# Sums over keys by half chunk, and the routing steps placed anew in the tile loop

### What is the reference?

```python
# x: (8, 1024, 128); 16 experts, top 2
q, k, v = (x @ w.T + b for w, b in ((w_q, b_q), (w_k, b_k), (w_v, b_v)))
attn = softmax(q @ k.T * scaling)
x = layernorm(x + (attn @ v) @ w_out.T + b_out)
probs = softmax(x @ Wr + br)
topk_w, topk_idx = top_k(probs, 2)
topk_w = topk_w / clip(sum(topk_w), 1e-9)
h = gelu(layernorm(x @ W1[e] + b1[e]) * g1[e] + be1[e])
y = sum over the two experts e of topk_w * (h @ W2[e] + b2[e])
x = layernorm(x + y)
```

### Which lines change?

The sums over the keys of a chunk are made in two halves of two tiles (256 columns) each: the first half in steps 2 and 3 of the chunk itself, the second in steps 0 and 1 of the next, each half copied by itself. Attention rows, statistics, picks, ranks and row numbers of a chunk go to other steps; `summed` gets a second buffer; setup products go to the first two tiles instead of the first four. GpSimd's residuals, low parts and scales go behind both scatters of an older chunk, and more of the scatters of s = 1 lie in the loop. `sum_bank` and `out_bank` give the last chunk banks that are free by then. The core of the diff:

```diff
 
+        def sum_bank(C, a):
+
+            return turned[:, 0, 0:HW] if C == A and a == 1 else value_sum[:, a * HW:(a + 1) * HW]
+
         def out_bank(C, a):
-            if C == B and a == 1:
-                return scores[0][:, 0, :]
-            if C == A:
-                return scores[1][:, a, :]
-            return work[:]
+            return scores[a][:, 0, :] if C == A else work[:]
         def rank_bank(C):
-            return scores[0][:, 1, :] if C in (B - 1, B) else work[:]
+            return scores[0][:, 1, :] if C == B else work[:]
...
             low_inputs(0)
             residual(0)
             residual(1)
-            for C in range(B):
-                if C % 2 == 0:
-                    low_inputs(C // 2 + 1)
-                scale(C)
-                if C:
-                    addresses(C - 1)
-                    scatter(C - 1, 0)
-                if 1 <= C < B - 1:
-                    scatter(C - 1, 1)
-                residual(C + 2)
-            scatter(B - 2, 1, range(0, 1))
-            scale(B)
-            addresses(B - 1)
-            scatter(B - 1, 0)
+            for C in range(1, CHUNKS):
+                if 3 <= C < A:
+                    addresses(C - 3)
+                    scatter(C - 3, 0)
+                    scatter(C - 3, 1)
+                if C < A:
+                    if C % 2:
+                        low_inputs((C + 1) // 2)
+                    residual(C + 1)
+                scale(C - 1)
+                if C >= B:
+                    addresses(C - 2)
+                    scatter(C - 2, 0)
+                    scatter(C - 2, 1, range(CHUNK if C == B else 2))
             scale(A)
-            addresses(B)
-            scatter(B, 0)
-            addresses(A)
-            scatter(A, 0)
-            scatter(B - 2, 1, range(1, CHUNK))
-            for C in (B - 1, B, A):
+            for C in (B, A):
+                addresses(C)
+                scatter(C, 0)
+            scatter(B - 1, 1, range(2, CHUNK))
+            for C in (B, A):
                 scatter(C, 1)
...
-            def weigh(C, r):
+            def weigh(C, a, h):
+
                 n, c = C // 2, C % 2
-                if r == 0:
-                    for h in range(2):
-                        pe.wait_ge(pT_ready[h], CHUNK * (C + 1))
+                dst, cols = sum_bank(C, a), slice(a * HW, (a + 1) * HW)
+                pe.wait_ge(pT_ready[h], CHUNK * C + HALF * (a + 1))
+                if h == 0:
+                    if C == 0 and a == 0:
+                        pe.wait_ge(setup_dve, SETUP_DVE)
+                    if C < A or a == 0:
+                        wait(pe, attnT_copied, 2 * C + a)
+                else:
                     pe.wait_ge(x_lo_ready, n + 1)
-                    if C == 0:
-                        pe.wait_ge(setup_dve, SETUP_DVE)
-                    wait(pe, attnT_copied, C)
-                for k in (2 * r, 2 * r + 1):
-                    h, i = k // KH, k % KH
-                    ends = dict(start=(k == 0), stop=(k == KT - 1))
+                for i in range(KH):
+                    ends = dict(start=(h == 0 and i == 0), stop=(h == 1 and i == KH - 1))
                     if h:
-                        mm = three_passes(value_sum[:], x_hi[n % 2][:, i, :], x_lo[n % 2][:, i, :],
-                                          pT[c][h][:, i, :], pT_lo[c][:, i, :], **ends)
+                        mm = three_passes(dst, x_hi[n % 2][:, i, :], x_lo[n % 2][:, i, :],
+                                          pT[c][h][:, i, cols], pT_lo[c][:, i, cols], **ends)
                     else:
-                        mm = pe.matmul(value_sum[:], x_tok[n][:, k, :], pT[c][h][:, i, :], **ends)
-                if r == 3:
+                        mm = pe.matmul(dst, x_tok[n][:, i, :], pT[c][h][:, i, cols], **ends)
+                if h:
                     mm.then_inc(values_ready, 1)
             def attend(C, a):
                 bank = out_bank(C, a)
-                pe.wait_ge(attnT_copied, C + 1)
+                pe.wait_ge(attnT_copied, 2 * C + a + 1)
...
                 if j in (1, 5):
-                    wait(pe, attn_taken, 2 * (C - 2) + 1)
-                elif j in (2, 6):
-                    wait(pe, attn_taken, 2 * (C - 2) + 2)
-                else:
+                    wait(pe, attn_taken, 2 * (C - 1) + 1)
+                elif j == 3:
+                    wait(pe, attn_taken, 2 * C)
+                project(n, i)
+
+            def route_step(n, j, C, projecting):
+                r, taken = j % CHUNK, PROJECTIONS * (n + 1)
+                if r == 0 and C >= 1:
                     wait(pe, rank_taken, C - 2)
-                project(n, i)
-
-            def route_step(n, j, C, projecting):
-                r = j % CHUNK
-                if r == 3 or C < 2:
-                    return
-                if projecting and j:
-                    pe.wait_ge(proj_taken, PROJECTIONS * (n + 1) + (j if j < 4 else j - 1))
-                elif r == 0:
-                    wait(pe, rank_taken, C - 3)
-                else:
-                    wait(pe, attn_taken, 2 * (C - 2) + r)
-                if r < 2 and C >= 2:
-                    attend(C - 2, r)
-                if r == 2 and C >= 3:
-                    rank_picks(C - 3)
+                    wait(pe, attn_taken, 2 * (C - 1))
+                    if projecting and j:
+                        pe.wait_ge(proj_taken, taken + 3)
+                    attend(C - 1, 0)
+                if r == 2 and C >= 1:
+                    if projecting:
+                        pe.wait_ge(proj_taken, taken + (2 if j < CHUNK else 5))
+                    else:
+                        pe.wait_ge(rank_taken, C - 1)
+                    attend(C - 1, 1)
+
+                if r == (3 if projecting else 1) and C >= 2:
+                    wait(pe, attn_taken, 2 * C if projecting else 2 * C - 1)
+                    if projecting and j < CHUNK:
+                        pe.wait_ge(proj_taken, taken + 3)
+                    rank_picks(C - 2)
+
+            def sum_step(C, r):
+
+                if r >= 2:
+                    weigh(C, 0, r - 2)
+                elif C:
+                    weigh(C - 1, 1, r)
             def batch(n):
                 projecting = n + 1 < NB
                 for j in range(TILES):
                     r = j % CHUNK
                     s, C = TILES * n + j, 2 * n + j // CHUNK
+                    last = s + 1 == NB * TILES
                     if j == TILES - 1 and projecting:
                         pe.wait_ge(proj_taken, PROJECTIONS * (n + 1) + 4)
-                    if s + 1 < NB * TILES:
+                    if not last:
                         score(s + 1)
+                    if n == 0 and j < 2:
+                        values_setup(2 * j)
                     if projecting:
                         project_step(n + 1, j, C)
                     turn(s)
-                    if C >= 1:
-                        weigh(C - 1, r)
-                    route_step(n, j, C, projecting)
-                    if n == 0 and j < 4:
-                        values_setup(j)
+                    if C == A:
+                        route_step(n, j, C, projecting)
+                        sum_step(C, r)
+                    else:
+                        sum_step(C, r)
+                        route_step(n, j, C, projecting)
+                    if n == 0 and j < 2:
+                        values_setup(2 * j + 1)
...
             for n in range(NB):
                 batch(n)
-            pe.wait_ge(rank_taken, B - 1)
-            attend(B, 0)
-            attend(B, 1)
-            weigh(A, 0)
-            weigh(A, 1)
-            rank_picks(B - 1)
-            weigh(A, 2)
-            weigh(A, 3)
             attend(A, 0)
+            weigh(A, 1, 0)
+            weigh(A, 1, 1)
+            rank_picks(B)
             attend(A, 1)
-            pe.wait_ge(rank_taken, B)
-            rank_picks(B)
...
-            def copy_values(C):
-                act.wait_ge(values_ready, C + 1)
-                wait(act, attn_ready, 2 * C)
-                act.copy(attnT[:], value_sum[:]).then_inc(attnT_copied, 1)
+            def copy_values(C, a):
+                act.wait_ge(values_ready, 2 * C + a + 1)
+                wait(act, attn_ready, 2 * C + a - 1)
+                act.copy(attnT[:, a * HW:(a + 1) * HW], sum_bank(C, a)).then_inc(attnT_copied, 1)
...
-            def route_step(C, r):
-                if r == 0 and C >= 3:
-                    exponent_of_logits(C - 3)
-                if r == 2 and C >= 2:
-                    normalise(C - 2)
-                if r == 3 and C >= 1:
-                    copy_values(C - 1)
             def batch(n):
                 projecting = n + 1 < NB
                 for j in range(TILES):
                     s = TILES * n + j
+                    C, r = s // CHUNK, s % CHUNK
+                    last = s + 1 == NB * TILES
                     if projecting and j in PROJECTION_AT:
```

(96 more changed lines are left out.)

### Where does the old version spend its time?

The page is one execution under the profiler, slowest core; times in us unless marked ns, Lnnn a source line. Parts: engine busy times, 40 slices in busy tenths (PEclk is TensorE's granted clock), DMA queues, the critical chain, the costliest instruction groups (busy, mean ns, idle before and its releaser), DMA issues.

```text
span 587.0 us, 12439 instructions
## 1 busy us (share of the span) xinstructions
PE 499.6 (85%) x3019; PEld 388.7 (66%) x3019; DVE 432.7 (74%) x2069; ACT 357.8 (61%) x868; POOL 354.9 (60%) x450
## 2 busy tenths in 40 slices
PE   8999999999999999999984579959998368888740
PEld 5877777777777778777763257747876256666530
DVE  5879788778887788888876357747877188888970
ACT  3757987567665766657652046646776257877740
POOL 1011157576566665766777776775777347767775
PEclk9999999999999999999997699989999769898855
DMA  5900000011001100010000565555431145555310
GB/s 171 276 12 1 1 18 30 29 37 33 20 24 39 38 25 23 29 39 32 29 29 29 138 150 141 152 149 139 110 95 52 41 127 148 139 147 144 107 45 0
DMA packets 54677, 43.85 MB, mean 75 GB/s; under 512 B 10825, under 2 KB 48409, under 8 KB 54608
## 3 DMA queue, kind: packets, MB, share of 16 engines
q1 hardware_dynamic: 44240, 25.44, 16.8%
q0 software_dynamic: 9216, 17.07, 8.9%
q10 hardware_dynamic: 1152, 0.54, 0.4%
HBM read 22.73 MB, written 22.35 MB: 77 GB/s over the span
## 4 chain that ended last, share of the span: by engine, by line
PE 52%; DVE 12%; SPq 11%; issue 10%; POOL 8%; DMA 3%; ACT 3%; POOLq 0%; ACTq 0%; DVEq 0%
PE value_sum L599 9%; PE turned L579 9%; POOL partial_rows L486 5%; SPq L346 5%; PE scores L499 5%; PE scores L501 4%; PE scores L500 4%; SPq L353 4%; PE work L608 2%; PE value_sum L501 2%; PE value_sum L499 2%; PE value_sum L500 2%; SPq L338 2%; DVE raw_max L1053 2%; DVE row_out L1339 2%
## 5 line engine op out<-in xcount | busy, mean ns | idle before, releaser
L446 POOL DMA_INDIRECT routed_rows<-x,place x128 | 125.7, 982 | 46.8 <-issue 33.7
L486 POOL DMA_INDIRECT out_dram<-row_out,row_in x80 | 78.7, 984 | 42.2 <-issue 25.1
L486 POOL DMA_INDIRECT partial_rows<-row_out,row_in x80 | 78.8, 984 | 31.0 <-issue 22.5
L1053 DVE TENSOR_REDUCE raw_max<-scores 128x1 f32<-128x1024 f32 x64 | 78.2, 1221 | 15.5 <-PE scores L501 14.9
L943 ACT ACTIVATE actT<-turned,g_cols 128x128 f32<-128x128 f32 x160 | 60.4, 457 | 41.6 <-PE turned L755 41.6
L825 ACT ACTIVATE probs<-scores,minus_max 128x1024 f32<-128x1024 f32 x64 | 72.1, 1127 | 9.6 <-DVE minus_max L1055 9.6
L579 PE MATMUL turned<-ident,probs 128*128 128x128 f32 x512 | 67.1, 274 | 2.7 <-ACT probs L825 2.5
L836 ACT COPY pT<-turned 128x512 f32<-128x512 f32 x64 | 37.4, 585 | 45.0 <-PE turned L579 45.0
L579 PEld LDWEIGHTS turned<-ident,probs 128*128 128x128 f32 x512 | 58.2, 141 | 10.0 <-ACT probs L825 5.1
L599 PE MATMUL value_sum<-pT,x_tok 128*128 128x512 f32 x128 | 60.2, 594 | 0.0
L499 PE MATMUL scores<-xT_hi,qT_hi 128*128 128x512 f32 x128 | 55.3, 432 | 0.2 <-DVE xT_lo L1005 0.2
(11 more groups left out here) (225 smaller groups left out, 1145.1 us busy)
## 6 DMA issues: line engine op xcount, KB each, us to landing
row_in<-routed_rows SPq DMA_DIRECT2D x160, 66.0 KB
partial_in<-partial_rows SPq DMA_DIRECT2D x80, 64.0 KB
x_tok<-in_L_attn_x_dram SPq DMA_DIRECT2D x8, 512.0 KB, 4.6
routed_rows<-x,place POOLq DMA_INDIRECT x128, 2.4
routed_rows<-pad_row SPq DMA_DIRECT2D x24, 66.0 KB
partial_rows<-row_out,row_in POOLq DMA_INDIRECT x80
out_dram<-row_out,row_in POOLq DMA_INDIRECT x80
partial_rows<-pad_row SPq DMA_DIRECT2D x16, 64.0 KB
```

What stands on the lines that cost most here:

```text
L446: pool.indirect_dma_start(routed[s], bass.IndirectOffsetOnAxis(ap=place[rows_buffer(C)][:, t, s:s + 1], axis=0), x1[rows_buffer(C)][:, t, ...
L486: pool.indirect_dma_start(target, bass.IndirectOffsetOnAxis(ap=index, axis=0), row_out[g % OUT_BUFFERS][:, t, :], None, bounds_check=size ...
L1053: then(dve.tensor_reduce(raw_max[:, b:b + 1], scores[b][:], AX.XY, ALU.max, negate=True))
```

### What were the times without the change?

| what | value |
|---|---|
| median of the timed runs | 587.8 us |
| the profiled execution, its own time | 588.84 us |
| its span in the trace | 587.0 us |
| TensorE busy over the span | 499.6 us (85%) |
| VectorE, ScalarE, GpSimd busy | 432.7, 357.8, 354.9 us |
| TensorE busy from 270 to 285 and 285 to 300 us | 15.00 and 15.00 us |
| TensorE busy from 315 to 330 us | 2.20 us |
| granted TensorE clock, mean | 0.932 |

### Faster or slower?

Change in run time: +1.6%.

| | before | after |
|---|---|---|
| median of the timed runs | 587.95 us (587.28 to 588.66) | 597.82 us (597.13 to 597.88) |
| ratio after to before, 95% interval | | 1.0163 (1.0148 to 1.0178) |
| span of the profiled execution | 587.0 us | 595.3 us |

The account below looks back on a forecast made before the run. The prediction took TensorE to bound the attention stage. Its terms, 4 us for passes plus 1 for setup minus 3.5 for the tail, gave +1.5 us, 589.3 us, with a range from 583 to 595.5.

Parts of the forecast that it names:

- Slower: Whole kernel: the outcome of a longer time after the change, given chance 0.48, against 0.34 for faster and 0.18 for same.
- TensorE bounds the attention stage: Attention stage: TensorE, busy 29.74 to 30.00 of every 30 us, sets when the last chunk's sums are ready.
- Passes of 256 columns, 4 us more: Split products over the keys, 16 chunks: 24 passes at 0.125 us replace 12 at 0.23 us, 4 us more.
- The rival by which weight loads hold short passes to 595 us: Products over the keys: short passes are held by their weight loads, giving 595 us; no chance of its own.
- Setup squeezed into two tiles, 1 us: Kernel start: setup products in two tiles instead of four wait for VectorE, about 1 us more.
- The tail, 3.5 us less: From last sums' copy to GpSimd's power, 6.4 us before: only half the work lies behind the last sum, 3.5 us less.
- GpSimd has its scatters done by then: Tail: GpSimd has finished its scatters by the time of its last power; part of the 3.5 us less.
- Fewer scatters at the end gain little: End: five fewer GpSimd scatters, 6.4 us, gain little, as the first delivery waited 2.46 us for a result.
- Deliveries run one behind the other from the first result: After the first delivery on GpSimd: deliveries follow one behind the other at 1.3 us each.

### Why was the prediction wrong?

The main cause of the 9.6 us is a circle of waits in the last chunk, made by where each engine's new steps stand in its order. TensorE stood 2.90 us for VectorE's picks (the chosen experts), whose ranks it makes, with the sums over the keys behind these; ScalarE stood 4.29 us for those sums, with the exponents of the picks' logits behind it; VectorE stood 5.52 us for these exponents, with the last maximum behind it. The last tile's exponentials started 13.15 us later than in the kernel before, where those of the tile six before it were 6.77 us late. With the picks put ahead of the maximum the kernel went from 1.0163 to 1.009 of before, with the exponents ahead as well to 1.0046 (1.0019 to 1.0073): 6.9 of the 9.6 us by the middle values. The width of the products alone made the kernel before 2.4 us longer (0.9 to 3.8). Slower had the largest chance in the forecast, but that is in part luck: no term of the sum stood for these waits.

- **TensorE bounds the attention stage, so its work there sets when the last chunk's sums are ready.** Right in the middle of the loop, wrong in the last chunk. TensorE was busy all of 240 to 270 us after, but 10.72 of 15 us from 300 to 315, and 13.98 there with picks and exponents ahead. This is the step that failed: the sum had terms for TensorE's work and the tail, and none for the new waits between engines in the last two chunks, where the diff places ranks, exponents and row numbers in an order of their own. The order was to be read from the diff: the picks behind the maximum, the ranks ahead of the sums, the exponents behind copy and normalising, the row numbers ahead of the maximum. The Trainium skill (TensorE: Matmul & The Clock Gate, Architectural detail) calls the queues of ScalarE and VectorE strict FIFO. The trace agrees: VectorE stood 5.52 us while scores of the last tile came ready behind it.
- **Passes of 256 columns, 4 us more.** The split products of the sums, at half their width, come twice as often. The sign was right, the size too large. They start 0.1195 us apart and not 0.125, only 0.004 over half of the 0.2315 at 512 columns: that passes of 18 and 36 columns start 0.11 us apart does not mean that such a part is added to every pass. That makes 16 x (24 x 0.1195 - 12 x 0.2315) = 1.4 us; the width alone measured 2.4 us (0.9 to 3.8). The rival by which weight loads hold short passes to 595 us fell with the same two numbers.
- **Setup squeezed into two tiles, 1 us.** It was 1.51 us by tile 2 (counted from 0). But the lag of 6.77 us behind the kernel before at tile 9 has about 2 us more than setup and the half chunk of sums moved ahead explain (6.77 - 1.51 - 3.2), where statistics and the means of the weights meet on VectorE. With one mean put three tiles later the kernel took 1.011 of before for 1.0163, and its trace was 1.0 us sooner at the last scatter; but the mean then held another maximum, and how the rest comes about is open.
- **The tail, 3.5 us less.** From the last copy of sums to GpSimd's power, with which its last scale begins, it was 1.3 us less (6.4 to 5.1). "GpSimd has its scatters done by then" was wrong: the circle also held back the scale before it (GpSimd waited 9.09 us for that variance), and its six scatters ran until 326.4 us, with the last variance ready at 324.8. With two of them put behind all scatters of the first picks, beside picks and exponents ahead, the last scale began 1.6 us sooner and the kernel took 0.9995 of before (0.9978 to 1.0013) for 1.0046; but the last scatter that the experts wait for began only 0.1 us sooner, so how the 3 us come about is open.
- **Fewer scatters at the end gain little.** Right: GpSimd waited 12.47 us for the first result, 2.46 before.
- **Deliveries run one behind the other from the first result, so a lag passes through.** Mostly right. But the lag behind the kernel before grew from 7.84 us at the last scatter of the first picks to 11.45 at the first delivery: 1.0 us in the landing of that scatter (3.30 us, for 2.28), 0.4 from the first row load to its first use, and 2.2 more from there at the lower clock (granted 0.50 from 351 to 358 us, where eight products took 2.08 us, for 1.16 before at 1.00). Some 3.1 us came back later, 2.6 of them in one wait of GpSimd, 4.55 us at 400 us before and 2.00 us at 409 us after.

### What carries over to other kernels?

When steps are moved between engines, write down for each engine what stands ahead of and behind each moved step in the first and the last rounds, and follow one result around: a wait costs whatever stands behind it in every queue it passes. A busy share of 100% in the middle of a loop says nothing of its last round. Work moved out of a tail is a gain only if its engine was what the next stage waited for.

### What did the runs show that was not expected?

- A stand of 2.90 us was followed by 3.08 us at a granted clock of 0.51, the lower of TensorE's two levels (1.2 GHz), which cost 1.33 us more: with the picks ahead the same ranks and sums took 1.75 us (301.92 to 303.67). A stand of 1.48 us before the ranks of the chunk before left the clock at 1.00. TensorE had turned probabilities ahead of the longer stand and made sums ahead of the shorter, so the two differ in more than their length.
- ScalarE's eight loads of padding rows took 7.42 us to issue after, 4.73 us before and 4.74 us with the width alone, 7.44 us with the picks ahead and with picks and exponents ahead. ScalarE's code was reordered in the slow ones; why that should matter is open, and that it cost time is not shown.

```profile
332.93 7.42 ACTq L933 DMA_DIRECT2D routed_rows<-pad_row  x8
340.38 1.28 ACT L934 ACT_TABLE_LOAD   x1 [10.16 <-issue]
```
